# Wo's raw weights, early loads of x and the constant rows of KS moved to other places in the opening of a fused attention and expert block

**Trace summary.** The page is one execution under the profiler, slowest core; times in us unless marked ns, Lnnn a source line. Parts: engine busy times, 40 slices in busy tenths (PEclk is TensorE's granted clock), DMA queues, the critical chain, the costliest instruction groups (busy, mean ns, idle before and its releaser), DMA issues.

```text
span 2509.5 us, 69339 instructions
## 1 busy us (share of the span) xinstructions
PE 2440.9 (97%) x25064; PEld 2179.6 (87%) x25064; DVE 2109.3 (84%) x5471; ACT 1650.2 (66%) x3559; POOL 1226.6 (49%) x1233
## 2 busy tenths in 40 slices
PE   3899999999999999999999999999999999999997
PEld 3788898898898898898888889889889889889886
DVE  5668888888888888888888888888888888888884
ACT  4556666666666676676667666666666666666652
POOL 5344455455455455455455455445445545545432
PEclk8689999999999999999999999999999999999998
DMA  8535544544644654653653564564554464465410
GB/s 157 86 62 90 99 74 87 100 76 84 101 77 81 102 79 80 101 86 77 97 89 76 94 93 75 91 97 74 88 99 76 85 100 78 82 101 79 71 40 24
DMA packets 226866, 213.69 MB, mean 85 GB/s; under 512 B 47184, under 2 KB 217816, under 8 KB 226528
## 3 DMA queue, kind: packets, MB, share of 16 engines
q1 hardware_dynamic: 226528, 209.26, 49.4%
HBM read 80.90 MB, written 22.37 MB: 41 GB/s over the span
## 4 chain that ended last, share of the span: by engine, by line
PE 95%; DVE 2%; issue 1%; POOL 1%; SPq 1%; DMA 0%; ACT 0%; POOLq 0%; DVEq 0%; ACTq 0%
PE ps_o L690 18%; PE ps_d L474 14%; PE ps_d L475 12%; PE ps_d L476 12%; PE ps_o L701 6%; PE ps_s L670 5%; PE ps_m L651 5%; PE ps_m L653 5%; PE ps_s L672 5%; PE ps_d L614 3%; PE ps_d L554 3%; PE ps_o L708 2%; PE ps_o L694 2%; PE ps_d L606 2%; PE ps_d L585 1%; PE ps_d L520 1%
## 5 line engine op out<-in xcount | busy, mean ns | idle before, releaser
L1046 DVE TENSOR_REDUCE mx<-ps_m 128x16 f32<-128x512 f32 x1024 | 699.0, 684 | 50.2 <-PE ps_m L653 44.5
L822 ACT ACTIVATE probs<-ps_s 128x512 f32<-128x512 f32 x1024 | 592.7, 592 | 157.2 <-PE ps_s L672 154.1
L690 PE MATMUL ps_o<-v_blk,probs 128*128 128x68 f32 x4096 | 660.9, 279 | 1.7 <-DVE o_grp L1064 0.9
L690 PEld LDWEIGHTS ps_o<-v_blk,probs 128*128 128x128 f32 x4096 | 555.4, 194 | 2.4 <-issue 1.1
L651 PE MATMUL ps_m<-KS,QS 96*128 96x128 bf16 x2048 | 346.0, 222 | 24.4 <-ACT KD L804 18.7
L670 PE MATMUL ps_s<-QS,KS 106*128 106x128 bf16 x2048 | 349.3, 224 | 2.8 <-DVE KS L994 2.8
L1294 POOL TENSOR_TENSOR s_act<-s_act,wexp 128x512 f32<-128x512 f32 x128 | 133.5, 1043 | 442.3 <-DVE wexp L1129 281.9
L653 PE MATMUL ps_m<-KD,QS 96*128 96x128 bf16 x2048 | 341.6, 220 | 0.0
L672 PE MATMUL ps_s<-QS,KD 106*128 106x128 bf16 x2048 | 341.1, 220 | 0.0
L670 PEld LDWEIGHTS ps_s<-QS,KS 106*128 106x128 bf16 x2048 | 190.5, 100 | 95.7 <-issue 81.6
L1064 DVE TENSOR_TENSOR o_grp<-ps_o,rsum 128x320 f32<-128x320 f32 x512 | 251.7, 492 | 17.6
(11 more groups left out here) (139 smaller groups left out, 6545.2 us busy)
## 6 DMA issues: line engine op xcount, KB each, us to landing
KS<-parts SPq DMA_DIRECT2D x384, 128.0 KB, 4.7
QS<-parts SPq DMA_DIRECT2D x384, 128.0 KB, 6.2
gates<-g_scr SPq DMA_DIRECT2D x64, 384.0 KB, 3.7
v_dil<-v_scr SPq DMA_DIRECT2D x256, 68.0 KB
x_in<-in_L_attn_x_dram SPq DMA_DIRECT2D x64, 256.0 KB, 4.2
x_res<-in_L_attn_x_dram SPq DMA_DIRECT2D x64, 256.0 KB, 2.8
out_dram<-x_res SPq DMA_DIRECT2D x64, 256.0 KB, 4.6
QS<-mT SPq DMA_DIRECT2D x256, 20.0 KB
```

The source lines that it names most:

```text
L690: mm = nc.tensor.matmul(bank[:, at:at + 4 * VW], pr[:, 1, :], v_blk[:, i, k * HP + j, :, :].rearrange("p g w -> p (g w)"), start=True, sto ...
L822: nc.scalar.activation(probs[:, t % PROBS, :, :, :].rearrange("p k n q -> p (k n q)"), ps_s[t % 2][:, :], ACT.Exp).then_inc(exp_done, 1)
L1046: nc.vector.tensor_reduce(mx[:, i, j, :, :].rearrange("p k s -> p (k s)"), ps_m[t % 2][:, :].rearrange("p (s n) -> p s n", n=ND), AX_X, AL ...
```

**Starting point.**

| what | before |
|---|---|
| median of 3 runs | 2512.07 us |
| the profiled execution's own time | 2511.31 us |
| its span | 2509.5 us |
| TensorE matmul busy, of the span | 2440.9 us (97%) |
| VectorE / ScalarE / GpSimd busy | 2109.3 / 1650.2 / 1226.6 us |
| chain that ended last: TensorE / VectorE / GpSimd / SyncE's queue | 95% / 2% / 1% / 1% |
| 0 to 50 us: TensorE busy / VectorE busy | 22.2 / 20.3 us |
| 50 to 100 us: TensorE busy / VectorE busy | 32.4 / 38.3 us |
| 100 to 120, 120 to 140, 140 to 180, 180 to 220 us: granted TensorE clock | 0.53, 0.71, 0.83, 1.00 |

**Computes.**

```python
mod = (silu(c) @ wmod).reshape(8, 6, 1, 256)
sa, ca, ga, sb, cb, gb = (mod[:, n] for n in range(6))
ga, gb = (sign(g) * max(abs(g), 0.25) for g in (ga, gb))
h = layernorm(x) * (1 + ca) + sa
q, k, v = (segments(h @ W + b) for W, b in ((Wq, bq), (Wk, bk), (Wv, bv)))
o = attn(q, k, v)                                   # softmax(q k^T / 4) v
for off in (-2, -1, 1, 2):                          # neighbour segments that exist
    o += 0.25 * attn(q, k[seg + off, ::4], v[seg + off, ::4])
x = x + ga * (o @ Wo + bo)
h = layernorm(x) * (1 + cb) + sb
w, e = softmax(top2(h @ gate_w))
x = x + gb * sum(w * ((silu(h @ Wu[e]) * (h @ Wv[e])) @ Wo_ffn[e]))
```

**Patch.** Wo's sixteen loads go from the setup to the start of SyncE's step -1 and get a semaphore of their own; their split is a function of its own, in VectorE's step -1 at t = 8. In steps -3 to 2, x of pair p + 5 is asked for ahead of both stacks of pair p + 3 instead of between them. GpSimd clears and VectorE fills the constant rows of one slot of KS a step, in steps -2 to 1, and TensorE and ScalarE wait for the new counts.

```diff
@@ sync
-            for j in range(HP):
-                for k in range(CH):
-                    row = (2 * j + k) % HP * DK
-                    loads += const_load(stage_o[row:row + DK, (j // 4) * DIM:(j // 4 + 1) * DIM],
-                                        wo[(k * HP + j) * DK:(k * HP + j + 1) * DK, :])
...
+            def load_wo():
+                for j in range(HP):
+                    for k in range(CH):
+                        row = (2 * j + k) % HP * DK
+                        const_load(stage_o[row:row + DK, (j // 4) * DIM:(j // 4 + 1) * DIM],
+                                   wo[(k * HP + j) * DK:(k * HP + j + 1) * DK, :], wo_in)
...
                 if p == -1:
+                    load_wo()
                     sp.wait_ge(pads_out, 32)
...
+                if p < RING - 1 and p >= -3 and on(p + 5):
+                    load_x(p + 5, u + 1)
                 if on(p + 3):
                     for n in range(2):
                         stacks(p + 3, a, n)
-                        if n == 0 and p < RING - 1 and on(p + 5):
-                            load_x(p + 5, u + 1)
                         if n == 0 and p == -1:
                             maxima(0, 0, 0)
@@ tensor, scores_for_exp
+                if t == 0 and p < RING:
+                    pe.wait_ge(setup_v, OUT_READY + p)
                 if t == 0 and p == 0:
-                    pe.wait_ge(setup_v, SETUP_V)
@@ scalar, exps
+                if t == 0 and p == 0:
+                    act.wait_ge(setup_v, OUT_READY)
@@ vector
             def other_weights():
-                setup_inc(nc.vector.tensor_copy(w_hi[:, 1536:2048], stage_o))
                 setup_inc(nc.vector.tensor_copy(w_hi[:, rest], stage[:, rest]))
-                setup_inc(low(1536, stage_o))
                 setup_inc(low(2048, stage[:, rest]))
+            def out_weights():
+                dve.wait_ge(wo_in, 16 * OUT_LOADS)
+                setup_inc(nc.vector.tensor_copy(w_hi[:, 1536:2048], stage_o))
+                setup_inc(low(1536, stage_o))
...
-            def own_rows(first):
-                dve.wait_ge(setup_p, SETUP_P if first else SETUP_P - 1)
-                for u in range(first, first + 2):
-                    rows = KS[STACK:P, u, :, :, :].rearrange("p j k t -> p (j k t)")
-                    setup_inc(nc.vector.tensor_scalar(rows, rows, onehot[STACK:P, OWN:NG], None, ALU.add))
+            def own_rows(u):
+                dve.wait_ge(setup_p, BLOCKS_CLEAR + u + 1)
+                rows = KS[STACK:P, u, :, :, :].rearrange("p j k t -> p (j k t)")
+                setup_inc(nc.vector.tensor_scalar(rows, rows, onehot[STACK:P, OWN:NG], None, ALU.add))
...
-                    if t == 15 and p == -1:
-                        own_rows(2)
+                    if t == 8 and p == -1:
+                        out_weights()
+                    if t == 15 and -1 <= p < RING - 2:
+                        own_rows(p + 2)
@@ gpsimd
             def clear_own_rows(first):
-                nc.gpsimd.memset(view(KS[STACK:P, first, 0, 0, 0:2].bitcast(F32), [(1, 4096)]),
+                nc.gpsimd.memset(view(KS[STACK:P, first, 0, 0, 0:2].bitcast(F32), [(1, 2048)]),
                                  0.0).then_inc(setup_p, 1)
...
-                    if t == 2 and p in (-2, -1):
+                    if t == 2 and -2 <= p < RING - 2:
                         pool.wait_ge(h_split, p + 4)
-                        clear_own_rows(2 * p + 4)
+                        if p == 1:
+                            pool.wait_ge(osum_done, 2)
+                        clear_own_rows(p + 2)
```

More of the change, by code:

```diff
@@ L58 @@
 QKV_LOADS = 8
-CONST_LOADS = 24
+CONST_LOADS = 8
+OUT_LOADS = 16
 SILU_READY = 3
@@ L62 @@
 QKV_READY = 10
-WEIGHTS_READY = 14
-OTHERS_READY = 29
-SETUP_V = 31
+WEIGHTS_READY = 12
+OTHERS_READY = 26
+OUT_READY = 28
 SETUP_A = 6
@@ L69 @@
 BLOCKS_CLEAR = 11
-SETUP_P = 13
 def view(ap, dims):
@@ L215, in adaln_block @@
         const_in = sem("const_in")
+        wo_in = sem("wo_in")
         gates_out = sem("gates_out")
@@ L971, in other_weights @@
                 rest = slice(2048, 5120)
-                setup_inc(nc.vector.tensor_copy(w_hi[:, 1536:2048], stage_o))
                 setup_inc(nc.vector.tensor_copy(w_hi[:, rest], stage[:, rest]))
-                setup_inc(low(1536, stage_o))
                 setup_inc(low(2048, stage[:, rest]))
                 assert setup[0] == WEIGHTS_READY
+            def out_weights():
+                dve.wait_ge(wo_in, 16 * OUT_LOADS)
+                setup_inc(nc.vector.tensor_copy(w_hi[:, 1536:2048], stage_o))
+                setup_inc(low(1536, stage_o))
+                assert setup[0] == OUT_READY
             def gate_rows():
@@ L1169, in step @@
                         assert setup[0] == OTHERS_READY
-                    if t == 15 and p == -1:
-                        own_rows(2)
-                        assert setup[0] == SETUP_V
+                    if t == 8 and p == -1:
+                        out_weights()
+                    if t == 15 and -1 <= p < RING - 2:
+                        own_rows(p + 2)
+                        assert setup[0] == OUT_READY + p + 2
                     if t == 4 and p == 0:
@@ L1326, in step @@
                         inv_std(ve1, rs1, ln1_var, p + 4, rs1_done)
-                    if t == 2 and p in (-2, -1):
+                    if t == 2 and -2 <= p < RING - 2:
                         pool.wait_ge(h_split, p + 4)
-                        clear_own_rows(2 * p + 4)
-                        pool.wait_ge(setup_p, SETUP_P if p == -1 else SETUP_P - 1)
+                        if p == 1:
+                            pool.wait_ge(osum_done, 2)
+                        clear_own_rows(p + 2)
+                        pool.wait_ge(setup_p, BLOCKS_CLEAR + p + 3)
                     if t in (4, 6) and on(p + 3):
```

**Outcome.** About level: a run takes 0.29% less time than it did.

| | before | after |
|---|---|---|
| median of 13 executions | 2512.75 us (2505.18 to 2514.24) | 2505.25 us (2499.06 to 2509.80) |
| ratio, 95% interval | | 0.9971 (0.9963 to 0.9979), 7.3 us less (5.3 to 9.3) |
| profiled execution: time, span | 2511.31, 2509.5 us | 2506.25, 2504.5 us |
| pair 0's first softmax scores on TensorE | 81.94 us | 76.95 us |
| mean granted clock of the span | 0.979 | 0.981 |

The account below looks back on a forecast made before the run. TensorE bounds nearly all the span; only the opening changes. Maxima about 8.5 us earlier, Wo's 2.4 us back half hidden, KS rows another 1.3 us: 7.4 to 9.8 us, forecast 2503.5 us, range 2496 to 2510.5.

Parts of the forecast that it names:

- x ahead of the stacks: Opening, VectorE: pair 2's x lands before it is wanted, so the weight split begins near 38.5 us instead of 43.41, 4.9 us.
- The maxima start about 8.5 us earlier: Opening: weight split 4.9 us earlier, Wo's two passes (0.83 and 1.52 us) and one KS slot (1.3 us) gone from before them.
- Wo's passes in the next step: Middle of the step after the first maxima: Wo's 2.4 us of split come back there, probably half hidden.
- The halved KS rows: At 81.94 us, where TensorE idles 2.83 us: the second half of VectorE's KS rows shrinks by another 1.3 us.
- The two passes of 1.3 us that move into steps 0 and 1: Steps 0 and 1: one KS slot of 1.3 us each falls where TensorE has work queued and should cost nothing.
- The sum: Whole opening: the gains less what comes back of Wo's passes make 7.4 to 9.8 us.
- The way to lose: Third step: Wo's 7.54 us of issues ahead of pair 2's stacks and maxima's rows, VectorE awaiting Wo; 2518 us with lower clock.

**Why the prediction was right in its direction and its time, and which step of it failed.**

**Where the time came from.** The main cause of the gain is the shorter opening: TensorE begins pair 0's softmax scores, an instant called the mark here, at 76.95 us instead of 81.94, 5.0 us earlier. The two profiled executions differ by 5.0 us over the whole span as well (2504.5 against 2509.5), in part by chance, since between 235 and 2460 us the lead is 3.0 to 4.3 us. The ratio over 13 executions of each kernel gives 7.3 us (5.3 to 9.3).

**x ahead of the stacks: right.** The prediction had VectorE's weight split begin near 38.5 us instead of 43.41, since pair 2's x, for which VectorE stood 14.92 us, would have landed before it was wanted. It began at 37.83; the x was asked for at 19.19 instead of 34.21. VectorE still stood 2.63 us for it, but ahead of a wait of 6.25 us for pair 1's values.

**"The maxima start about 8.5 us earlier": this step failed.** VectorE was indeed free for them 9.1 us earlier (51.98 against 61.06). But the maxima need pair 1's key stacks too, and TensorE's first ones came 2.4 us earlier (53.03 against 55.45), VectorE's 7.3, with 1.75 us of a new wait. TensorE no longer waits 4.50 us for VectorE in the midst of the maxima, so its next work, the first projection of pair 2, came 5.2 us earlier (57.59 against 62.77): that is what was left of the 8.5. The stacks, the loads of a pair's keys into KS, hang on a chain of their own: ScalarE's and GpSimd's passes over the keys, six issues, the transfer, ScalarE's `KD`. GpSimd's first pass began 5.6 us earlier (36.27 against 41.87), its third took 2.53 us instead of 1.20, and `KD` could start 6.4 us after the stacks' last issue instead of 4.9. With only pair 2's x moved ahead, so that pair 3's x was asked for behind these stacks (45.15) and not ahead of them (35.24), that took 4.6 us, and the first maxima came at 50.88. VectorE's lead was real, and a second chain that ends at the same place took 3.3 of the 8.5 us. The prediction followed one input of the maxima and left the other unpriced.

On the GpSimd pass, the Trainium skill, "SBUF — State Buffer", section "Who interferes with whom", says that VectorE and GpSimd share one pair of ports, and that of two instructions that both need it the one issued first holds it throughout. The traces agree: after the change VectorE's cast ran from 37.83 to 40.00, and the third pass, begun at 38.46, ended at 40.99, 1.0 us behind it; before, the pass began at 44.04, 0.2 us ahead of a cast, and took 1.20.

**Wo's passes in the next step: cheaper than forecast.** The prediction had 2.4 us come back, half hidden. They took 1.4 us in their new place, with no wait for Wo's landing, and did not end the stretch.

**The halved KS rows.** The prediction had the second half of KS's constant rows, for which TensorE waited 2.83 us at the mark, give 1.3 us there. VectorE's rows now end at 76.44, but the mark is released by the landing of the rows of QS that hold the maxima, at 76.82, with 1.96 us of TensorE idle. From the first projection of pair 2 to the mark it takes 19.4 us after and 19.2 before, so the 1.3 us did not come: the stretch ends on a transfer that the sum did not hold, level with VectorE. The two passes of 1.3 us that move into steps 0 and 1 cost nothing visible: TensorE waited for none of them.

**The sum.** 7.4 to 9.8 us were forecast at the mark; 5.0 came. Less 5.0 us the time would be 2507.7, still within the forecast range of 2496 to 2510.5. That it came out at 2505.25, as near as this to the 2503.5 forecast, is luck: 2.3 us of the 7.3 are not in the traces' opening, and nothing in the sum stands for them.

**The way to lose: the right queue, the wrong wait.** The prediction named Wo's issues, 7.54 us of SyncE, standing in the third step ahead of the maxima's rows, and VectorE waiting for Wo. The issues took 8.51 us there and VectorE waited for nothing. What they delay is pair 0's near values, the load of its neighbour segments' values, and that set the mark in three variants of the change. Where pair 2's key stacks were asked for 1.2 us or less behind the near values (Wo's move alone; the change with x's order put back; the change with only pair 2's x ahead) the maxima's rows landed 8.2 to 8.8 us after their last issue, and the gain was 2.8, 0.75 and 1.3 us (in the last two no gain at all lies within the interval). Wo's own transfers had landed before these stacks were asked for in all three (at 64.74 against 65.72 with x's order put back). With 3.1 us or more between them they landed after 3.1 to 4.7 us. The whole change is on the good side with 3.1 us: x's order lets SyncE finish Wo's issues 2.3 us earlier (61.09 against 63.35) than with that order put back, while pair 2's parts are ready no earlier (65.49 against 65.72). One execution with SyncE waiting for the near values before the stacks brought the landing from 8.2 back to 4.7 us, though the wait itself took that gain.

**What is late in the queues.** The landing records show each of the two near-value transfers land in two parts and each of the two transfers of the maxima's rows in five. In the three slow kernels four of those ten parts came 3.6 to 4.4 us behind the other six, and the near values themselves took 8.3 to 9.3 us from their last issue instead of 5.2. So only some of the parts are held up. The Trainium skill, "DMA: Bandwidth & Descriptors", section "Why a DMA increments its semaphore by 16 and not by 1", says that a transfer uses as many engines as divide the outermost sizes of both its sides, at most 16, and the lowest-numbered of them. The traces agree in the number of parts, two for the near values with an outermost size of 2 and five for the rows with one of 5, and four late parts of ten are what two shared engines would give; which engine carried what they do not record.

**So the parts do not simply add up, and they are not substitutes.** Alone each gave 2.5 to 3.0 us, together 8.3 by addition and 7.3 as measured (5.3 to 9.3). But two at a time they fall short: Wo's move and the KS rows gave 0.75, which the interval does not part from nothing, where 5.3 would be their sum; x's order and the KS rows gave 3.0, where it would be 5.5 and the interval ends at 5.3. The third pair, x's order with Wo's move, was not tried, so what the KS rows add to these two is not known.

**What stays open.** The 2.3 us of the 13 executions beyond the traces are not located. Over the whole change and the seven variants timed ten times or more, the gain differs from the mark's lead in one trace by -1.3 to +2.6 us, so such a difference is no larger than the scatter of the comparison. It goes with the granted clock: 8 of 13 executions of the kernel after had a mean of 0.981 or more, 6 of 10 with pair 4's x put back, whose mark is the earliest (75.72), and 10 of the 70 of the kernel before that were timed beside the variants. A trace shows where such a difference may lie: with Wo put back, one execution was granted 1.00 from 140 to 180 us, where the kernel after shows 0.83, and took 2501.78 us, against 2510.0 to 2510.8 for six executions of the same kernel at 0.979. Part of that is the shorter opening itself, whose low clock counts in the mean: 5 us at 0.50 in 2510 would move it by 0.001. Why the kernel after would be granted more beyond that was not tried. Open is also whether the stacks hold up the near values or the near values the rest.

**What to carry to other kernels.**

Where an engine comes free earlier, price every input of what it is to do next, and follow each back by its own chain: here the other chain, key stacks through GpSimd and a transfer, left 5.2 of 8.5 us. Loads that are moved to a later step are issued ahead of that step's small transfers, so compare, before and after, how far apart those small transfers and the large ones behind them are asked for: with 3.1 us between them instead of 1.2 the transfer that TensorE waited for landed earlier here, though it was asked for 2.4 us later. A transfer that lands in few parts is the first to look at. Try parts of a change together as well as alone, since two of these three parts measured 2.8 and 2.5 us alone and 0.75 together, which is clearly less than their sum, if not clearly less than either.

**What the runs showed of the hardware.**

- Where two loads of near values (68 KB each) were asked for 1.0 to 1.2 us ahead of six key stacks (128 KB each), a later pair of transfers of 20 KB each landed 8.2 to 8.8 us after its last issue, in three kernels; with 3.1 us or more between them it took 3.1 to 4.7 us, in five. The pair lands in ten parts; in the three slow ones four of these came 3.6 to 4.4 us behind the other six.
- The same sixteen issues of Wo took SyncE 7.43 to 7.68 us in the setup, in four kernels, and 8.39 to 8.69 us in the third step, in six.
- One GpSimd pass of 128x512 took 1.15 us alone and 2.53 us where a cast of VectorE had begun 0.6 us ahead of it; begun 0.2 us ahead of a cast it took 1.20.
- The granted clock of one stretch differs between executions. The windows of the kernel after show a stretch at the lower level (1.2 GHz, 0.50) and one with a mean of 0.83, which was partly at the higher (2.4 GHz); in one execution with Wo put back that second stretch was granted 1.00. The columns are the stretch, its length, the busy time of TensorE, its weight loads, VectorE, ScalarE and GpSimd, the granted clock, DMA's share and GB/s:

```profile
100.00:120.00 20.00, 20.00 (x147) 17.72 (x147) 10.60 (x22) 10.91 (x23) 3.27 (x4) 0.50 0.59 88
...
140.00:180.00 40.00, 39.03 (x338) 34.11 (x338) 29.46 (x73) 23.22 (x51) 15.43 (x17) 0.83 0.35 63
```

  TensorE was busy for 20.00 of 20 us in the stretch at 0.50, and for 39.03 of 40 in the one at 0.83.
